# Two matmuls instead of three for the shared-expert chunk of an output product

**Trace summary.** One profiled execution on the slowest core, in us unless ns is written; L12 is line 12 of the kernel. 1 busy time (PEld: TensorE's weight loads), 2 busy tenths in 40 slices (PEclk: granted clock), 3 DMA queues, 4 the chain that ended last, 5 costly groups with the idle time before them and its releaser, 6 DMA issues. The chain is left out here.

```text
span 1566.3 us, 18481 instructions
## 1 busy us (share of the span) xinstructions
PE 1335.0 (85%) x5155; PEld 860.2 (55%) x5155; DVE 1028.2 (66%) x2690; ACT 642.8 (41%) x1065; POOL 704.0 (45%) x588
## 2 busy tenths in 40 slices
PE   5699975666665299999999289999999999999998
PEld 2311222222222077777776257777777777777776
DVE  4598854555553388888886567766677666776652
ACT  2277633223332256565664133343333433334431
POOL 2166577777776233333334335333444343443321
PEclk9699988887888599999999579999999999999999
DMA  9599767777776766565653413222322222332111
GB/s 356 218 269 263 264 109 134 131 121 131 130 131 108 200 179 221 186 216 186 217 177 118 164 54 108 82 81 83 121 102 99 80 80 108 107 107 74 41 54 42
DMA packets 109516, 221.36 MB, mean 141 GB/s; under 512 B 14384, under 2 KB 14540, under 8 KB 108702
## 3 DMA queue, kind: packets, MB, share of 16 engines
q1 hardware_dynamic: 91550, 178.69, 33.5%
q0 software_dynamic: 17920, 42.12, 15.0%
HBM read 137.05 MB, written 83.72 MB: 141 GB/s over the span
## 5 line engine op out<-in xcount | busy, mean ns | idle before, releaser
L824 PE MATMUL bank<-edge_h,same 128*128 128x512 f32 x320 | 196.1, 771 | 117.1 <-ACT edge_h L450 117.1
L1528 POOL TENSOR_TENSOR hid_low<-work,hid_high 128x512 fp32r<-128x512 f32 (+1 forms) x80 | 108.2, 1353 | 255.4 <-ACT hid_high L1567 255.4
L1060 POOL TENSOR_TENSOR square_sum<-square_sum,z_square 128x512 f32<-128x512 f32 (+1 forms) x79 | 110.1, 1394 | 219.1 <-ACT z_square L1102 219.1
L824 PEld LDWEIGHTS bank<-edge_h,same 128*128 128x128 f32 x320 | 75.8, 248 | 236.6 <-ACT edge_h L450 120.5
L1799 PE MATMUL bank<-y_high,w_in_high 128*128 128x512 f32 (+1 forms) x400 | 165.6, 414 | 1.4 <-DVE y_low L1662 1.4
L1836 PE MATMUL bank<-w_out_high,hid_high 128*128 128x512 f32 (+1 forms) x395 | 159.2, 403 | 0.2 <-issue 0.2
L388 POOL DMA_INDIRECT gsum<-rows_out,scatter_at x80 | 128.8, 1610 | 67.7 <-DMA gsum<-rows_out,scatter_at 49.8
L1799 PE MATMUL bank<-y_low,w_in_high 128*128 128x512 f32 (+1 forms) x400 | 157.8, 394 | 0.0
L1799 PE MATMUL bank<-y_high,w_in_low 128*128 128x512 f32 (+1 forms) x400 | 157.8, 394 | 0.0
L1836 PE MATMUL bank<-w_out_high,hid_low 128*128 128x512 f32 (+1 forms) x395 | 155.9, 395 | 0.0
L1836 PE MATMUL bank<-w_out_low,hid_high 128*128 128x512 f32 (+1 forms) x395 | 155.7, 394 | 0.0
(11 more groups left out here) (257 smaller groups left out, 2799.4 us busy)
## 6 DMA issues: line engine op xcount, KB each, us to landing
wq_wk<-in_x SPq DMA_DIRECT2D x39, 512.0 KB, 4.3
sum_in<-gsum SPq DMA_DIRECT2D x19, 1032.0 KB, 9.3
x_in<-in_x SPq DMA_DIRECT2D x19, 1024.0 KB, 7.4
zbuf<-z_rows SPq DMA_DIRECT2D x19, 1024.0 KB, 5.3
z_in<-zbuf SPq DMA_DIRECT2D x19, 1024.0 KB, 5.2
rows<-in_x SPq DMA_DIRECT2D x19, 1024.0 KB, 5.2
out<-rows SPq DMA_DIRECT2D x19, 1024.0 KB, 4.3
gsum<-rows_out SPq DMA_DIRECT2D x5, 2064.0 KB, 22.2
```

What stands on the lines that cost most here:

```text
L824: last = nc.tensor.matmul(bank[2 * s + b][:], same[:, r, a, b * P:(b + 1) * P], edge_h[:, s, a, :], start=(a == 0), stop=(a == 1))
L1060: nc.gpsimd.tensor_tensor(square_sum[0:n, :], square_sum[0:n, :], z_square[0:n, tile % 2, :], ALU.add).then_inc(square_added, 1)
L1528: nc.gpsimd.tensor_tensor(hid_low[:, s, c, 0:width], product[:, c % 2, 0:width], hid_high[:, s, c, 0:width], ALU.subtract).then_inc(hid_lo ...
```

**Old kernel.**

| What | Value |
|---|---|
| Median of three runs | 1577.16 us (1576.82 to 1577.47) |
| Span of the profiled execution | 1566.3 us |
| TensorE matmuls (PE) | 1335.0 us busy, 85%, 5155 matmuls |
| VectorE (DVE) | 1028.2 us busy, 66% |
| GpSimd (POOL) | 704.0 us busy, 45% |
| ScalarE (ACT) | 642.8 us busy, 41% |
| Stretch 960 to 1100 us: PE busy, granted clock | 140.00 us, 1.00 |
| Stretch 1100 to 1300 us: PE, DVE, POOL busy | 200.00, 138.74, 83.57 us |
| Stretch 1300 to 1500 us: PE, DVE, POOL busy | 200.00, 137.51, 81.42 us |

**Task.**

```python
h = relu(einsum('sbd,edf->sbef', x, W1) + b1)      # 8 experts, F = 64
y = einsum('sbef,efd->sbed', h, W2) + b2
out = einsum('sbe,sbed->sbd', comb, y)             # comb: two weights per token
hs = relu(einsum('sbd,df->sbf', x, Ws1) + bs1)     # shared expert
out = out + 1.0 / K * (einsum('sbf,fd->sbd', hs, Ws2) + bs2)   # K = 2
```

**Patch.** The shared chunk has room in its lower 64 rows. After the change the high matmul takes the low part of the shared expert's hidden values in the lower half and their high part in the upper half, both against the high weights. The low matmul takes the high part of the hidden values in the upper half against the low weights, and the gate's weights, now in three blocks of eight and two rows of ones, in the lower half against high and low parts of the biases. GpSimd's subtraction for this chunk is gone; VectorE does it, and one small copy more, per group. ScalarE rounds the shared values a second time. The weights are prepared accordingly in the stage ahead (`convolution`): four more loads, two more roundings by ScalarE and three operations of VectorE in place of one.

```diff
+        for k in range(2):
+            sp.dma_start(w_out[k * HALF:(k + 1) * HALF, CH, :], t["L0_ffn_Ws2"]).then_inc(e_loaded, 16)
...
+                        nc.scalar.activation(w_out_high[:, SH, :], w_out[:, CH, :], ACT.Copy, scale=0.5
                                              ).then_inc(out_high_ready, 1)
+                        nc.scalar.activation(w_out_low[:, SH, :], w_out[:, SH, :], ACT.Copy).then_inc(out_high_ready, 1)
...
+        def split_last():
+
+            dve.wait_ge(out_high_ready, CH + 1)
+            nc.vector.tensor_scalar(w_out[:, CH, :], w_out_low[:, SH, :], takes_high[:, 0:1], None, ALU.mult)
+            o.then(nc.vector.tensor_tensor(w_out[:, SH, :], w_out[:, SH, :], w_out_low[:, SH, :], ALU.subtract))
+            nc.vector.scalar_tensor_tensor(w_out_low[:, SH, :], w_out[:, SH, :], takes_low[:, 0:1],
+                                           w_out[:, CH, :], ALU.mult, ALU.add)
...
             s = r % 2
             width = sum(group_tiles(z, i))
-            pool.wait_ge(shared_high, i + 1)
-
-            pool.wait_ge(ln_rstd_ready, i + 1)
-            pool.wait_ge(scaled, count_of(i + 1, len(group_tiles(z, i + 1))) if next_group(z, i, 1) else
-                         count_of(i, z.LAST_T))
-            wait_unless_first(pool, hid_low_ready, HC * i)
-            nc.gpsimd.tensor_tensor(hid_low[HALF:P, s, SH, 0:width], shared_relu[HALF:P, 0:width],
-                                    hid_high[HALF:P, s, SH, 0:width], ALU.subtract).then_inc(shared_low, 1)
-            pool.wait_ge(shared_low, i + 1)
             if next_group(z, i, 2):
                 scale(i + 2, s)
...
+            nc.scalar.activation(hid_low[HALF:P, s, SH, 0:width], shared_relu[HALF:P, 0:width], ACT.Copy)
...
-            nc.scalar.activation(hid_high[0:COMB, s, SH, 0:width], gate_bank[0:COMB, 0:width], ACT.Copy
+            nc.scalar.activation(hid_low[0:COMB, s, SH, 0:width], gate_bank[0:COMB, 0:width], ACT.Copy
                                  ).then_inc(comb_ready, 1)
...
             nc.vector.tensor_copy(comb_in[:, 0:nt, 0:NE], comb_high[:, 0:nt])
+            nc.vector.tensor_copy(comb_in[:, 0:nt, 2 * NE:3 * NE], comb_high[:, 0:nt])
             nc.vector.tensor_tensor(comb_in[:, 0:nt, NE:2 * NE], comb[:, 0:nt], comb_high[:, 0:nt],
                                     ALU.subtract).then_inc(comb_in_ready, 1)
+            dve.wait_ge(shared_high, i + 1)
+            nc.vector.tensor_tensor(hid_high[0:HALF, s, SH, 0:width], shared_relu[HALF:P, 0:width],
+                                    hid_high[HALF:P, s, SH, 0:width], ALU.subtract).then_inc(shared_low, 1)
             if more:
                 add_shift(i + 1, after, 3)
...
-                    for m, w in ((hid_high, w_out_high), (hid_high, w_out_low), (hid_low, w_out_high)):
+                    if k == SH:
+                        pairs = ((hid_high, w_out_high), (hid_low, w_out_low))
+                    else:
+                        pairs = ((hid_high, w_out_high), (hid_high, w_out_low), (hid_low, w_out_high))
+                    for m, w in pairs:
                         last = nc.tensor.matmul(out_bank[tile % 2][0:n, :], m[:, s, k, at], w[:, k, :],
-                                                start=(k == order[0] and m is hid_high and w is w_out_high),
+                                                start=(k == SH and m is hid_high),
                                                 stop=(k == order[-1] and m is hid_low))
```

More of the change, by code:

```diff
@@ L890, in convolution @@
     b_hidden = ew.b_hidden
-    w_in, w_out = sb("w_in", [P, DC, CH * P]), sb("w_out", [P, CH, D])
+    w_in, w_out = sb("w_in", [P, DC, CH * P]), sb("w_out", [P, CH + 1, D])
     w_out_scale = sb("w_out_scale", [P, 1])
+    takes_low, takes_high = sb("takes_low", [P, 1]), sb("takes_high", [P, 1])
     iota_i = sb("iota_i", [P, GT, NE], I32)
@@ L1014, in _ @@
                      t["L0_ffn_W2"].rearrange("(c e) f d -> (e f) c d", e=2)).then_inc(e_loaded, 16)
+        for k in range(3):
+            sp.dma_start(w_out[k * NE:(k + 1) * NE, SH, :], t["L0_ffn_b2"]).then_inc(e_loaded, 16)
         for k in range(2):
-            sp.dma_start(w_out[k * NE:(k + 1) * NE, SH, :], t["L0_ffn_b2"]).then_inc(e_loaded, 16)
-        sp.dma_start(w_out[2 * NE:2 * NE + 1, SH, :],
-                     t["L0_ffn_bs2"].rearrange("(a d) -> a d", a=1)).then_inc(e_loaded, 16)
+            sp.dma_start(w_out[3 * NE + k:3 * NE + k + 1, SH, :],
+                         t["L0_ffn_bs2"].rearrange("(a d) -> a d", a=1)).then_inc(e_loaded, 16)
         sp.dma_start(w_out[HALF:P, SH, :], t["L0_ffn_Ws2"]).then_inc(e_loaded, 16)
+        for k in range(2):
+            sp.dma_start(w_out[k * HALF:(k + 1) * HALF, CH, :], t["L0_ffn_Ws2"]).then_inc(e_loaded, 16)
         with nc.allow_non_contiguous_dma("gate's weights and biases, small"):
@@ L1031, in _ @@
             sp.wait_ge(z_saved[s], 16 * (NG // 2))
-    LOADS = NE + 10
+    LOADS = NE + 14
     W_IN_STEP, W_OUT_STEP = 1, NG - 4
@@ L1043, in _ @@
         nc.gpsimd.affine_select(out=w_out_scale[:], in_=w_out_scale[:], compare_op=ALU.is_ge, fill=1.0,
-                                base=-2 * NE, pattern=[[0, 1]], channel_multiplier=1).then_inc(tables, 1)
+                                base=-3 * NE, pattern=[[0, 1]], channel_multiplier=1).then_inc(tables, 1)
+        po.then(nc.gpsimd.memset(takes_low[:], 1.0))
+        po.then(nc.gpsimd.affine_select(out=takes_low[:], in_=takes_low[:], compare_op=ALU.is_ge, fill=0.0,
+                                        base=-2 * NE, pattern=[[0, 1]], channel_multiplier=1))
+        nc.gpsimd.affine_select(out=takes_low[:], in_=takes_low[:], compare_op=ALU.not_equal, fill=0.0,
+                                base=-3 * NE, pattern=[[0, 1]], channel_multiplier=1).then_inc(tables, 1)
         nc.gpsimd.memset(pick[0], 1.0)
@@ L1128, in step @@
                     act.wait_ge(e_set, 3)
-                    for k in ((c, SH) if c == DC - 1 else (c,)):
-                        nc.scalar.activation(w_out_high[:, k, :], w_out[:, k, :], ACT.Copy
+                    nc.scalar.activation(w_out_high[:, c, :], w_out[:, c, :], ACT.Copy).then_inc(out_high_ready, 1)
+                    if c == DC - 1:
+                        nc.scalar.activation(w_out_high[:, SH, :], w_out[:, CH, :], ACT.Copy, scale=0.5
                                              ).then_inc(out_high_ready, 1)
+                        nc.scalar.activation(w_out_low[:, SH, :], w_out[:, SH, :], ACT.Copy).then_inc(out_high_ready, 1)
             if len(tiles) == GT:
@@ L1213, in _ @@
             low(0, 0, c)
-        dve.wait_ge(tables, 3)
+        dve.wait_ge(tables, 4)
+        nc.vector.tensor_scalar(takes_high[:], takes_low[:], -1.0, 1.0, ALU.mult, ALU.add)
         nc.vector.tensor_copy(ew.expert_no[:], iota_i[:])
@@ L1262, in step @@
                 split_w_out(DC - 1)
-                split_w_out(SH)
+                split_last()
         in_pairs(dve, NG, step)
@@ L1687, in _ @@
         o.then(nc.vector.memset(comb_in[:], 0.0))
-        nc.vector.memset(comb_in[:, :, 2 * NE:2 * NE + 1], 1.0)
+        nc.vector.memset(comb_in[:, :, 3 * NE:3 * NE + 2], 1.0)
         for s in range(2):
-            nc.vector.tensor_copy(hid_high[0:HALF, s, SH, :], zero3[:])
             nc.vector.tensor_copy(hid_low[0:HALF, s, SH, :], zero3[:])
@@ L1814, in spread @@
             wait_unless_first(pe, product_ready, HC * i + c)
-            nc.tensor.matmul(spread_bank[:, 0:width], pick_expert[:, c, :], hid_high[0:COMB, s, SH, 0:width],
+            nc.tensor.matmul(spread_bank[:, 0:width], pick_expert[:, c, :], hid_low[0:COMB, s, SH, 0:width],
                              start=True, stop=True).then_inc(weights_spread, 1)
```

**Forecast.** The prediction took gapless TensorE as the bound: 1558.8 us if nothing else moved. Waits outweigh the saving, losing 12 to 27 us in groups, less about 2 at the end, plus about 1 for weights: 1590 us, range 1566 to 1605.

**After the run.** New time over old: 1.0068, so slower.

| | median | lowest to highest | runs |
|---|---|---|---|
| before | 1576.99 us | 1575.66 to 1577.47 | 4 |
| after | 1586.70 us | 1585.37 to 1589.87 | 4 |

The ratio is 1.0068, with a 95% interval of 1.0053 to 1.0082: 9.7 us more.

A forecast was written before the change was run, and what follows sets the result against it.

The forecast's parts named there:

- VectorE's own added work: Per group, ahead of the normalised rows: a 64x512 subtraction and a small copy on VectorE, about 0.7 us.
- lost in the groups: In some 18 groups, 0.7 to 1.5 us lost in each: 12 to 27 us.
- gained at the end: Where no next group is prepared, about 2 us gained.
- The saving: TensorE, 14 matmuls per output tile instead of 15, at 0.2327 us: 0.93 us per group, 18.4 us from all 79 removed.
- The path: VectorE's work from one group's last product to the next statistics releases ScalarE's normalised rows for TensorE: about 0.8 us slack.
- The net loss per group: TensorE's wait of 1.6 to 2.5 us against 0.93 us saved: 0.7 to 1.5 us lost per group.
- a world in which GpSimd's earlier start costs nothing: Rival: wait stays 0.6 us, 0.3 us gained per group, 1571 us; chance of faster by over 0.2%: 0.25.
- GpSimd's earlier start: Four multiplications start near 1234.2, not 1237.55, and meet four VectorE additions: 1.0 to 1.9 us more in the chain.
- The added preparation of weights: Extra weight preparation, once in the kernel: about 1 us more.

**Why the prediction of 1590 us held, and which steps missed.**

The measured outcome is slower by 9.7 us, 1586.70 us against 1576.99, and the main cause is this: in each group of four token tiles TensorE now waits 1.69 us for the normalised rows of the next group, which is more than the 0.93 us that the removed matmuls save. The rows come later because VectorE's chain of work that leads to them is 1.76 us longer, about half by VectorE's own added work and half by GpSimd's earlier multiplications. (The 1.69 us are the wait by the period, the time from one group to the next; the gap that the trace shows in TensorE's rows is 1.58 to 1.63 us in most groups.) The forecast was 1590 us, in a range of 1566 to 1605. Its own terms, 12 to 27 us lost in the groups, 2 gained at the end and 1 for the weights, add up to 11 to 26 us, so 1590 lay near their low end.

**The saving was sized right.** Fourteen matmuls per output tile in place of 15, at 0.2327 us, are 0.93 us per group and 18.4 us in all. In the run that kept the packed matmuls but restored both GpSimd's delay and the early release of the rows, TensorE waited for nothing, the period fell from 32.94 to 32.05 us and the time by 19.4 us, to 1557.06 us.

**The path was named right.** VectorE's chain from the last product of one group to the statistics of the next had 0.78 us of slack against TensorE's transposes. The forecast had 0.8 us, though the times that it set against each other, 1250.2 and 1251.10, lie 0.9 us apart; in the trace the first normalised tile is ready 0.83 us ahead of its transpose, of which TensorE needs 0.05 us to begin. The chain grew by 1.76 us (18.31 to 20.07). TensorE comes 0.70 us earlier, by three removed matmuls. 1.76 + 0.70 - 0.78 = 1.68 us of wait; the period shows 33.70 - 32.01 = 1.69 us, where 32.01 is the old period less 0.93. (Against the 32.05 us of the run without a wait it is 1.65 us.) The net loss per group is 0.76 us, within the forecast 0.7 to 1.5 us, at its low end.

**VectorE's own added work**, forecast at 0.7 us, measures 0.87 us. With GpSimd's subtraction restored, into a tile that nothing reads, so that only this part was left, the time was 1570.71 us. The forecast had named 1571 us for a world in which GpSimd's earlier start costs nothing. That the two agree is luck in part: the forecast got there by 0.3 us gained per group, and the period fell by 0.14. Of the 6.3 us by which this run's experts' stage is shorter than before, the 16 periods give 1.6 and the stretches ahead of the first group and behind the sixteenth period 5.0 us.

**GpSimd's earlier start** was the term that was mis-sized: the forecast put it at 1.0 to 1.9 us, and it is 0.93 us with VectorE's subtraction out of the way (chain 19.24 us) and 0.96 us in the old kernel with only GpSimd's order changed. Four additions stretch beside the four multiplications, as forecast: 1.79, 1.76, 1.18 and 1.79 us. But the forecast gave too little back: the two additions that had met GpSimd before (1.48 us beside the subtraction that the change removes, 1.78 us beside a multiplication) and the pair of small comparisons, which took 1.29 us and now 0.29 us, come off. The difference between the kernel after and the run with GpSimd's delay restored is 16 us, 1586.70 to 1570.71. Its period accounts for 0.90 us per group (33.70 - 32.80), which is 14.4 us in 16 groups, and the rest is mainly the two steps that follow.

**Missed: TensorE's clock.** The forecast had no term for it. In the kernel after, five of the 16 groups between 941.64 and 1489.17 us take 35.2 to 35.3 us and not 33.7, though the wait in them is the same 1.6 us. The reason is a granted clock of half its full speed, 1.2 GHz in place of 2.4, for some 3.4 us behind the wait. Stretches of the kernel after (length, busy times, granted clock, DMA):

```profile
976.91:1010.59 33.68, 32.08 (x145) 24.41 (x144) 24.35 (x58) 13.22 (x22) 13.33 (x10) 1.00 0.27 98
1010.59:1045.88 35.29, 33.71 (x145) 25.66 (x144) 24.36 (x58) 13.22 (x23) 13.35 (x10) 0.95 0.27 87
...
1198.00:1199.00 1.00, 0.00 (x0) 0.00 (x0) 0.78 (x3) 0.58 (x1) 0.18 (x1) 1.00 0.00 0
1199.00:1200.00 1.00, 0.72 (x5) 0.72 (x6) 0.60 (x2) 1.00 (x3) 0.00 (x0) 0.82 0.00 0
1200.00:1201.00 1.00, 1.00 (x4) 0.81 (x4) 0.00 (x0) 1.00 (x2) 0.00 (x0) 0.50 0.00 0
1201.00:1202.00 1.00, 1.00 (x3) 0.75 (x3) 0.14 (x1) 1.00 (x3) 0.00 (x0) 0.50 0.00 0
1202.00:1203.00 1.00, 1.00 (x4) 0.78 (x3) 0.55 (x1) 0.34 (x1) 0.58 (x1) 0.50 0.00 0
1203.00:1205.00 2.00, 2.00 (x10) 1.26 (x9) 0.19 (x1) 0.67 (x1) 0.72 (x1) 0.99 0.00 0
```

Two neighbouring groups hold the same 145 matmuls; the second takes 1.61 us more, at a mean of 0.95. That is about 8 us over the five groups. In the two runs with a wait of 0.8 us, GpSimd's delay restored or VectorE's subtraction moved behind the release, no such stretch appears: the granted clock is 1.00 from 979 to 1500 us in both. The count of five is that of one execution, the longest of four.

**Missed: the first group.** The forecast treated it like the others. It became 5.7 us shorter (29.74 to 24.01 us, between the ScalarE activations that open it and the next). It took 24.0 us in each of the three kernels in which GpSimd multiplies first, the old kernel with only this order changed among them, and 29.4 to 30.0 us in the three in which it doesn't. In the kernel before, GpSimd's multiplications at its start fell on VectorE's chain of tiny operations for the choice of experts:

```profile
909.71 1.29 POOL L1519 TENSOR_TENSOR hid_low<-shared_relu,hid_high 64x512 fp32r<-64x512 f32 x1 [12.15 <-ACT hid_high L1578]
911.07 5.01 POOL L1503 TENSOR_TENSOR z_in<-z_in,bn_rows 128x512 f32<-128x512 f32 x4
...
911.14 2.50 DVE L1736 TENSOR_TENSOR chosen<-expert_no,top_no 128x32 f32<-128x32 f32 x2
913.56 1.30 DVE L1741 TENSOR_SCALAR weight<-ratio 128x4 f32<-128x4 f32 x1
```

In the kernel after they run ahead of that chain, where the same two take 0.29 and 0.16 us, and VectorE's release of the rows comes 10.0 us after the group's opening activation in place of 13.4 us. The first group before and after (length, busy times of TensorE, its weight loads, VectorE, ScalarE and GpSimd, granted clock, DMA):

```profile
907.58:937.32 29.74, 23.84 (x89) 17.43 (x90) 17.12 (x46) 12.93 (x22) 12.46 (x10) 0.83 0.20 71
917.63:941.64 24.01, 21.03 (x89) 15.57 (x90) 15.66 (x51) 13.22 (x23) 6.14 (x5) 0.93 0.26 88
```

TensorE does the same 89 matmuls. It stands idle for 2.98 us in place of 5.90, and is busy 2.8 us less at the higher mean clock: about half of the gain each.

**The sum of the experts' stage**, kernel after against before: -1.8 us ahead of the first group's activation (its cause stays open), -5.7 us in the first group, +20.5 us in the next 16 (12.2 from the period, about 8 from the clock), -1.3 us in the last two intervals and -1.7 us in the tail, where no next group is prepared: +10.0 us. The two missed steps have opposite signs, +8 and -5.7 us, so that the forecast time came so near to the measured one is luck in part. The added preparation of weights, forecast at 1 us, costs between 0.5 and 1.9 us: the convolution stage and what follows up to the first row transpose take 346.6 to 346.9 us in the four kernels with the new preparation, and 345.1 and 346.1 us in the two with the old one.

In the kernel after, additions of two tiles in SBUF (the memory on the chip that holds the tiles) take 1.18 to 1.79 us beside a multiplication of GpSimd and 0.68 us alone, while the statistics, with one input, stay at 0.68 us beside it. The Trainium skill, page "SBUF — State Buffer", section "SBUF: two separate sides", says that VectorE and GpSimd share one pair of ports under an exclusive lock, held for a whole instruction, and that a VectorE operation with two inputs in SBUF needs it against a GpSimd operation that reads SBUF. The trace agrees.

**What to carry to other kernels.**

Work taken from a busy engine counts only as far as every engine that feeds it keeps ahead: read the slack of each feeding chain (here 0.78 us) and set it against both the work added to that chain and the time by which the consumer now comes earlier. An operation taken off an engine that isn't the bottleneck is not neutral: it may have been holding other work out of the way, and its removal moves that work onto a critical neighbour. Here two edits that touch no matmul, GpSimd's operation kept as a delay and VectorE's moved behind the release, turned +0.7% into -1.2%.

**What the runs showed of the hardware.**

- A wait of TensorE of 1.6 us (1.9 at the longest) once per 33.7 us group was followed in five of 16 groups by a stretch of 3.4 us at half the full clock (0.50 granted), worth 1.6 us each time, and in the other eleven by none. Waits of 0.8 us were followed by none in two runs. What picks the five groups wasn't tried.
- VectorE's very small operations stretch beside GpSimd as well: one of 128x4 numbers took 1.30 us beside GpSimd's multiplications and 0.16 us without.
- GpSimd pays too: its four multiplications took 6.85 us where they met four additions of VectorE, and 5.77 us where they met one addition and a pair of small comparisons.
